# The 39 expert tiles of a cross-attention and mixture-of-experts layer: two-tile loop or written-out programs

## What was changed

All 41 steps of all five engines are written out, so `j` is a Python number everywhere. With that the gathers of every tile take `idx_get[:, j:j+1]` itself as their row list, without the copy to `get_now` and the wait for it (the branch `dyn` of `gather` is no longer reached). TensorE's wait for the last expert's low weights, which stood in every turn of the loop, stands once, at tile 5. Matmuls, tiles, buffers and the order of work within each engine stay.

```diff
         def expert_steps(eng, step):
 
-            for j in range(HEAD):
-                step(j, j % 2)
-            with eng.Fori(HEAD // 2, (J - 5) // 2) as v:
-                step(2 * v + 1, 1)
-                step(2 * v + 2, 0)
-            for j in range(J - 4, J + 2):
+            for j in range(J + 2):
                 step(j, j % 2)
...
                     w_at = pe.value_load(tile_off[0:1, col], min_val=0, max_val=(E - 2 if static and j < HEAD else E - 1) * WE)
-                    if not static:
+                    if j == HEAD:
                         pe.wait_ge(s["wlo_last"], 4)
```

## What the kernel has to compute

```python
x = x + xattn(layernorm(x), ctx, ctx, abundance, ...)       # 16 heads
xf = layernorm(x).reshape(2048, 256)
scores = softmax(xf @ gate_w.T)
_, sel = top_k(scores + expert_bias, 2)
# rows sorted by expert, each scaled by its score; for each expert e (hidden width 704):
h = silu(xe @ w1[e]) * (xe @ w3[e])
out.at[token_idx].add(h @ w2[e])
x = x + out
```

## Where the time went without the edit

| | |
|---|---|
| three runs, median (lowest to highest) | 396.05 us (395.67 to 399.64) |
| the profiled execution's own time / its span | 397.82 us / 396.1 us |
| mean granted TensorE clock, share of full speed | 0.971 |
| PE / PE weight loads busy, share of span | 89% / 66% |
| DVE / ACT / POOL busy, share of span | 62% / 49% / 58% |
| 196 to 356 us (tiles in the loop): mean DMA share, granted clock | 0.77, 1.00 |
| 356 to 372 us (tiles written out): mean DMA share, granted clock | 0.86, 1.00 |

### Its profile

How to read it: one execution, slowest core, us unless ns; L and a number is a source line. 1 busy time by engine, 2 the same in 40 slices (tenths; PEclk the granted TensorE clock), 3 DMA queues, 4 the chain that set the end, 5 groups by cost and what they waited for, 6 DMA issues and landing times.

```text
span 396.1 us, 9876 instructions
## 1 busy us (share of the span) xinstructions
PE 354.0 (89%) x2614; PEld 260.0 (66%) x2615; DVE 244.2 (62%) x650; ACT 194.3 (49%) x332; POOL 229.1 (58%) x283
## 2 busy tenths in 40 slices
PE   1895998998999999889999999999999999999960
PEld 1674887877777646556766776667667766777750
DVE  3788777867676677587455555665566556655520
ACT  3577888887798320564434333434343433343320
POOL 7356997894889412316555656565646565655341
PEclk9898999989899998999999999999999999999996
DMA  6935897885894153258777777777777877899610
GB/s 195 373 58 141 215 234 213 228 238 139 230 277 151 41 200 87 55 128 141 132 133 135 126 142 131 132 126 135 135 129 126 146 134 126 130 149 123 90 23 0
DMA packets 119348, 57.92 MB, mean 146 GB/s; under 512 B 96050, under 2 KB 113980, under 8 KB 119324
## 3 DMA queue, kind: packets, MB, share of 16 engines
q1 hardware_dynamic: 111232, 47.73, 51.9%
q0 software_dynamic: 7488, 9.48, 15.5%
q10 hardware_dynamic: 604, 0.41, 0.4%
HBM read 26.78 MB, written 9.37 MB: 91 GB/s over the span
## 4 chain that ended last, share of the span: by engine, by line
PE 75%; DVE 11%; ACT 4%; issue 3%; DMA 3%; POOLq 1%; SPq 0%; POOL 0%; DVEq 0%; ACTq 0%
PE sc L1496 13%; PE sc L1498 11%; PE sc L1497 11%; PE bank L1383 7%; PE bank L1525 6%; PE bank L1522 6%; PE bank L1524 5%; PE bank L1420 3%; PE ptps L1434 2%; DMA w_hi<-n_L_xattn_in_proj_weight 2%; PE bank L1400 2%; DVE o_sb L1033 2%; ACT w_hi L650 1%; DMA out<-xn,put_now 1%; PE sc L1312 1%
## 5 line engine op out<-in xcount | busy, mean ns | idle before, releaser
L622 POOL DMA_INDIRECT out<-xn,put_now x39 | 62.7, 1608 | 73.3 <-issue 47.3
L1496 PE MATMUL sc<-w_hi,arena 128*128 x312 | 97.8, 313 | 4.9 <-DVE arena L1195 1.9
L819 ACT ACTIVATE arena<-sc,slot_score 128x352 f32<-128x352 f32 x78 | 43.2, 554 | 111.2 <-PE sc L1498 110.9
L1497 PE MATMUL sc<-w_hi,arena 128*128 x312 | 97.5, 313 | 0.0
L1498 PE MATMUL sc<-w_lo,arena 128*128 x312 | 97.5, 313 | 0.0
L1195 DVE SCALAR_TENSOR_TENSOR arena<-sc,slot_score,arena 128x352 f32<-128x352 f32 x78 | 45.4, 583 | 79.6 <-ACT arena L819 79.5
L533 POOL TENSOR_TENSOR w_lo<-stage_w,w_hi 128x1408 f16<-128x1408 f32 (+1 forms) x28 | 62.8, 2256 | 10.1 <-ACT w_hi L650 9.9
L1522 PE MATMUL bank<-w_hi,arena 128*128 x234 | 63.8, 273 | 3.1 <-DVE xn L1208 1.8
L1525 PE MATMUL bank<-w_lo,arena 128*128 x234 | 61.7, 273 | 0.0
L1524 PE MATMUL bank<-w_hi,arena 128*128 x195 | 53.2, 273 | 0.0
L1496 PEld LDWEIGHTS sc<-w_hi,arena 128*128 128x128 f16 x312 | 30.5, 98 | 28.2 <-issue 14.2
(11 more groups left out here) (218 smaller groups left out, 597.0 us busy)
## 6 DMA issues: line engine op xcount, KB each, us to landing
stage_w<-in_L_ffn_w SPq DMA_DIRECT2D x16, 704.0 KB, 5.0
stage_w<-in_L_ffn_w SPq DMA_DIRECT2D x8, 384.0 KB, 4.1
stage_w<-in_L_ffn_w SPq DMA_DIRECT2D x8, 256.0 KB, 4.5
out<-arena SPq DMA_DIRECT2D x16, 128.0 KB, 2.0
table<-xn SPq DMA_DIRECT2D x16, 128.0 KB, 2.2
arena<-in_x SPq DMA_DIRECT2D x2, 768.0 KB, 8.6
stage_w<-in_L_ffn_w SPq DMA_DIRECT2D x16, 64.0 KB, 4.3
arena<-arena SPq DMA_TRANSPOSE x52, 4.5
```

The source lines that it names most:

```text
L622: pool.indirect_dma_start(out=rows_out, out_offset=bass.IndirectOffsetOnAxis(ap=put_now[par][:, 0:1], axis=0), in_=y_sb[par], in_offset=No ...
L819: act.activation(sil[par].rearrange("p (c n) -> p c n", c=2)[:, c, :], h1_ps[:, c, :], ACT.Silu, scale=slot_score[par][:, 0:1]).then_inc(s ...
L1496: pe.matmul(ps[:, c, :], gT[par][:, k, :], w_hi[:, cols], start=k == 0, stop=False)
L1497: pe.matmul(ps[:, c, :], gT[par][:, KD + k, :], w_hi[:, cols], start=False, stop=False)
```

## A guess before measuring

TensorE was taken to bound the expert tiles; 6.3 us for the loop's tiles plus 0.4 us for entry turned 396.05 into 389.4 us, and half a microsecond for code fetch gave 390.0 us, range 388.3 to 394.0 us.

## Measured

The edit saved 1.2% of the run time.

| | before | after |
|---|---|---|
| median of 15 runs (lowest to highest) | 397.93 us (394.37 to 403.83) | 393.12 us (390.19 to 394.51) |
| profiled execution's own time / span | 397.82 / 396.1 us | 393.44 / 391.6 us |

The ratio is 0.9883, with a 95% interval from 0.9854 to 0.9912: faster by 1.2%, 4.7 us of 397.93 (3.5 to 5.8). The ratio leaves out runs disturbed by a lower clock, the medians do not.

The account below looks back on a forecast made before the run.

Parts of the forecast that it names:

- 0.21 us at the start of each tile: TensorE, the loop's 30 tiles: register waits and address work delay the first weight load; removing them saves 6.3 us.
- entering the loop: TensorE, before the looped tiles: entering the loop costs 0.41 us of issue, which the change removes.
- fetching the longer program: More code fetched through DMA engines that are three quarters busy: about half a microsecond allowed for it.
- POOL's saving: POOL's gathers: dropping the copy to get_now and its 0.80 us wait saves POOL time, off the path.
- The way to the other side: POOL's puts, one in flight: 5.65 us apart, not 5.44, TensorE waits once slack is used; time near 393 us.

## Review

### Why the prediction was right, and where it was off

**The cause.** The forecast said that the loop costs TensorE 0.21 us at the start of each tile, by waits and address work that hold up the first weight load, and that the change takes this away. That is what happened. The 30 tiles that had been in the loop went from 5.65 to 5.46 us each, and the idle time of their first weight loads from 10.2 us at 31 edges to 1.2 us at 4. TensorE's own instruction stream is what sets this: with only TensorE written out, and its load of the weight offset moved from the tile's edge into the middle of the tile before, the tiles took the same 5.46 us although the other four engines still looped. With those four written out and TensorE in the loop they took 5.70 us, and the time did not fall (ratio 1.0013, 0.9964 to 1.0061). With a second load of the offset added at each edge of the written-out kernel they took 5.82 us. With TensorE alone written out and its load left at the edge they took 5.58 us, and its time did not clearly fall (ratio 0.9968, 0.9925 to 1.001): the load took up to 1.03 us there, and what lengthens it is open. How the loop's cost divides between the branch, the waits and the addresses is not shown.

**Its size.** The forecast was 30 x 0.21 = 6.3 us, plus 0.4 us for entering the loop. Measured were 5.5 us: four tiles after the change still slipped, by 0.09 to 0.38 us, 0.76 us in all. The entry gave 0.6 us, since tile 5 started 6.01 us after tile 4 before and 5.43 us after. Two of the slips stand at the two longest loads of the weight offset in that stretch, 0.94 and 0.73 us where the median is 0.61; the largest, 0.38 us, ends a wait for a transpose; for the fourth, 0.11 us, the profile shows no cause. With all five engines written out and matmuls put in ahead of tile 2 the same 30 tiles took 165.81 us, so that only 3.6 us were gone: the size of the gain varies between executions. The forecast allowed 0.5 us for fetching the longer program, and no run separates such a cost. The profile page of after counts 26 packets on the larger instruction queue where before had 13, and between the slips tiles follow each other at 5.44 us. The Trainium skill, page "Runtime: NRT & Kernel Launch", section "Instruction fetch mechanics", says that a long program is streamed block by block with its cost mostly hidden; the trace agrees as far as those tiles go.

**The step that failed.** The sum had no term for the tiles ahead of the loop, whose code is the same. In the profile after, tile 2 waited for a transpose and then ran 3.4 us at half clock, so that the five opening tiles took 28.0 us and not 26.5 (first matmul of tile 0 to that of tile 5). Counted with tile 2's start this gave back 2.1 us: 0.5 us by the later start and 1.6 us by the clock. With this the start of tile 38 adds up: 5.5 us from the tiles and 0.6 us from the entry, less 2.1 us, and 0.35 us by which tile 0 started earlier, are the 4.4 us measured. Of the eight kernels profiled here, four show the half clock at tile 2: there the wait was for the transpose and lasted 2.45 to 2.83 us. In the other four it lasted 0.18 to 1.93 us, and the clock stayed whole in tile 2. Among the first four is a kernel with four engines still looping, and among the others one with all five written out and the copy put back, so it does not go with the change. Whether it is commoner after the change than before stays open, and with it how much of it is in the medians. Over the whole execution the clock was no lower: the mean granted clock of 15 runs of after was 0.966, that of 25 runs of before, taken with the experiments, 0.964. Matmuls put into that gap left the time at 393.10 us, but the one profile with them had no late transpose there, so whether the wait brings the half clock is not settled.

**The number.** The forecast gain was 6.05 us (396.05 to 390.0), 1.5%; measured were 4.7 us, 1.2%, with an interval from 0.9 to 1.5%, so that the gain is over 1% is likely but not certain. The base differs too: the three runs of before gave 396.05 us, 15 gave 397.93, and 1.9 of the 3.1 us by which the time lies above the forecast come from that.

**The gathers.** The forecast held POOL's saving to be off the path. With the copy to `get_now` and its wait put back into the written-out kernel the 30 tiles took 5.49 us each, 0.9 us more in all than without them, and the kernel took 392.37 us. Two profiles of the same written-out tiles differ by 1.9 us, so no gain from this half of the change is shown.

**The way to the other side.** The fear was the chain of puts: a gather close behind its put makes the put longer, and the next then waits for it, 5.65 us from put to put. The gather did move up, but the puts did not become the limit. This is POOL's timeline after:

```profile
266.79 1.60 POOL L617 DMA_INDIRECT out<-xn,put_now  x1 [2.29 <-DVE xn L1203]
268.70 1.00 POOL L586 DMA_INDIRECT arena<-table,arena  x1 [0.31 <-issue]
...
272.23 1.60 POOL L617 DMA_INDIRECT out<-xn,put_now  x1 [2.30 <-DVE xn L1203]
```

The gather starts 1.91 us behind the put, yet the next put comes after 5.44 us, and it waits for VectorE's copy of the result, not for the put before. Of POOL's 97.1 us idle ahead of puts 74.8 were such waits. Another 22.2 us, at nine puts, were waits for the put before, so the chain did bite now and then. The put of the kernel before on which the fear rested took 4.7 us to land; in the middle of the run after (212 to 310 us) the median was 3.9 us:

```profile
DMA to landing us min/median/max: 3.7/3.9/5.2
```

TensorE itself waited little. These are all the waits of its matmuls from 155 to 390 us after (us in total, times, longest):

```profile
PE sc L1491 <- DMA arena<-x: 2.7, 2, 2.4
PE bank L1517 <- DVE xn L1203: 1.8, 1, 1.8
PE bank L1517 <- ACT arena L829: 1.3, 1, 1.3
PE sc L1491 <- DVE arena L1179: 0.7, 1, 0.7
```

The time that the fear gave, near 393 us, is close to the measured 393.12 us, but by the higher base: the tiles took 5.46 us and not the loop's 5.65.

### What to carry to other kernels

Where one engine is almost always busy, look at the few tenths of a microsecond at the edge of its tiles: its sequencer has to do the branch, the loads and the waits within the time that its queued work covers. Before writing out a loop on every engine, find whose stream shows at that edge and move register loads to where more work is queued: here one engine written out with its load in the middle of the tile gave the same tiles as five written out. A tile that needs a value from memory for its addresses can have it loaded a tile early.

### What was not expected of the hardware

- The same 4-byte load into TensorE's register takes between 0.3 and 1.0 us. In the middle of a tile its median was 0.31 us (298 to 627 ns). At the edge it was 0.43 us with the loop and 0.61 us written out, and the longest 1.03 us with TensorE alone written out. What makes it long wasn't settled. The Trainium skill, page "DMA: Bandwidth & Descriptors", section "Latency and other measured facts", gives a floor of about 600 ns for such a load; here it went down to 0.30 us, so for this chip the measurement decides.
- Taking the loop out of four engines while the bounding one keeps it brought the tiles nothing: 5.70 against 5.65 us. That they are slower is not shown, as the 1.6 us between these two profiles is less than the 1.9 us between two of the same code.
- TensorE dropped to half its clock for 3.4 us after a wait of 2.45 us at tile 2. In eight profiles it did so there after the four waits of 2.45 to 2.83 us, and after none of the four of 0.18 to 1.93 us.
